# Attention on one core: one burst of sums for the steps of 384, 256 and 128 queries, and at most two pieces of the maxima beside a unit

### Which function is being tuned?

```python
scores = jnp.einsum('bhqd,bhkd->bhqk', q, k) * scale
scores = jnp.where(causal[None, None], scores, -jnp.inf)
probs = jax.nn.softmax(scores / TEMP, axis=-1)
...
probs = probs * gate
out = jnp.einsum('bhqk,bhkd->bhqd', probs, v)
```

### What was edited?

The steps of 384, 256 and 128 queries (1, 2, 3 and 9, 10, 11) become one set, where the step of 384 had been a set by itself; a group has 8 sets in place of 10. The sums of a set are issued after the scores of the next, so those of step 0 and step 8 now come behind the scores of steps 3 and 11. The pieces are dealt out anew, with two fewer in the second half of a group's units, two more in the first, and two fewer beside the last tile of the projection.

```diff
-FIRST_PIECES = {5: 5, 6: 4, 7: 6, 8: 4, 9: 6, 10: 4, 11: 6, 12: 6, 13: 7, 14: 6, 15: 6}
+FIRST_PIECES = {5: 5, 6: 4, 7: 6, 8: 4, 9: 6, 10: 4, 11: 6, 12: 6, 13: 7, 14: 6, 15: 4}
...
-NARROW = [(s, s + 1) for s in range(NSTEP - 1) if STEPS[s][3] + STEPS[s + 1][3] < QUAD]
+NARROW = [(s, s + 1, s + 2) for s in range(NSTEP - 2) if STEPS[s][3] + STEPS[s + 1][3] + STEPS[s + 2][3] <= 6 * P]
 SETS = sorted([(s,) for s in range(NSTEP) if not any(s in t for t in NARROW)] + NARROW)
...
-BESIDE = [2, 1, 2, 1, 3, 2, 1, 1, 2, 1, 2, 2, 2, 2, 2, 2, 2, 2, 3, 3]
+BESIDE = [2, 2, 2, 2, 2, 2, 2, 1, 2, 1, 2, 2, 2, 2, 2, 2, 2, 2, 2, 2]
```

### What did one profiled run look like?

How to read it: one execution, slowest core, us unless ns; L and a number is a source line. 1 busy time by engine, 2 the same in 40 slices (tenths; PEclk the granted TensorE clock), 3 DMA queues, 4 the chain that set the end, 5 groups by cost and what they waited for, 6 DMA issues and landing times. The chain is left out here.

```text
span 1814.6 us, 31217 instructions
## 1 busy us (share of the span) xinstructions
PE 1727.0 (95%) x10436; PEld 933.3 (51%) x10436; DVE 1492.4 (82%) x4738; ACT 951.0 (52%) x1284; POOL 616.1 (34%) x737
## 2 busy tenths in 40 slices
PE   7999899999999999999999999889999999999997
PEld 4555443443434444444434344456666666666665
DVE  7888678888888888888888886488888888888876
ACT  3554466666666666666666666433333333333331
POOL 7767511001020110111101102165555455555443
PEclk9999999999999999999999999899999999999999
DMA  6997644556363545646564542010100000110000
GB/s 196 266 246 200 189 82 71 83 76 106 55 109 69 97 79 80 95 72 96 78 94 79 90 76 56 23 48 1 44 26 23 23 23 23 37 33 23 12 12 35
DMA packets 141807, 141.82 MB, mean 78 GB/s; under 512 B 52710, under 2 KB 106086, under 8 KB 141670
## 3 DMA queue, kind: packets, MB, share of 16 engines
q1 hardware_dynamic: 141676, 140.17, 37.8%
HBM read 87.89 MB, written 42.99 MB: 72 GB/s over the span
## 5 line engine op out<-in xcount | busy, mean ns | idle before, releaser
L370 DVE CUSTOM_DVE_ANT_0 masked<-mx,future 128x512 bf16<-128x512 f32 (+3 forms) x1464 | 733.7, 552 | 124.0 <-PE mx L342 116.4
L1141 ACT ACTIVATE pt<-st 128x1024 f32<-128x1024 f32 (+2 forms) x640 | 581.9, 940 | 316.3 <-PE st L1052 214.4
L1499 PE MATMUL psum<-hold,xqT 128*128 128x352 f32 x1024 | 318.6, 465 | 13.4 <-DVE h L1747 6.4
L1068 PE MATMUL oo<-pt,vg 128*32 128x512 f32 (+3 forms) x3072 | 314.0, 496 | 0.4 <-ACT pt L1141 0.4
L1049 PE MATMUL st<-hold 99*128 99x512 bf16 (+3 forms) x1152 | 296.9, 328 | 0.9
L342 PE MATMUL mx<-hold 96*128 96x512 bf16 (+3 forms) x1080 | 281.6, 329 | 16.9 <-DVE mneg L370 11.4
L1499 PEld LDWEIGHTS psum<-hold,xqT 128*128 128x128 f32 x1024 | 191.1, 192 | 115.5 <-DVE hold L1706 8.4
L342 PEld LDWEIGHTS mx<-hold 96*128 96x128 bf16 x1080 | 89.9, 97 | 236.0 <-DVE mneg L370 167.7
L391 POOL CAST mparts<-mneg 128x32 bf16<-128x32 f32 x32 | 6.7, 209 | 557.5 <-DVE mneg L379 546.6
L1052 PE MATMUL st<-identb,future 128*128 128x128 bf16 x1024 | 195.6, 220 | 0.0
L1522 PE MATMUL psum<-hold,hT 128*128 128x256 f32 (+1 forms) x768 | 188.7, 387 | 0.0
(11 more groups left out here) (132 smaller groups left out, 2154.7 us busy)
## 6 DMA issues: line engine op xcount, KB each, us to landing
hold<-qk_parts SPq DMA_DIRECT2D x288, 128.0 KB, 6.4
qk_parts<-parts SPq DMA_DIRECT2D x128, 192.0 KB, 3.1
attn<-in_x SPq DMA_DIRECT2D x16, 512.0 KB, 5.9
v_gated<-vp SPq DMA_DIRECT2D x16, 512.0 KB, 4.6
vraw<-v_gated SPq DMA_DIRECT2D x32, 256.0 KB, 5.0
attn<-oT SPq DMA_DIRECT2D x256, 32.0 KB
rs<-inverse_sums SPq DMA_DIRECT2D x32, 256.0 KB
hold<-in_x SPq DMA_DIRECT2D x16, 512.0 KB, 4.2
```

Source lines behind the costliest of these rows:

```text
L370: dve.tensor_tensor_reduce(out=env["masked"][:, bank_of(e), at:at + w], in0=bank[:, at:at + w], in1=mask, scale=-1.0, scalar=-MASKED, op0= ...
L1068: mm = pe.matmul(OO[32 * j:32 * j + 32, at:at + w], vg[:, G % VRING, kt, 32 * j:32 * j + 32], pt[:, s % RING, j, 0:w], start=(kt == 0), st ...
L1141: act.activation(pt[:, s % RING, heads[0]:heads[-1] + 1, 0:w], unit(u), ACT.Exp, scale=EXP_SCALE).then_inc(exp_done, 1)
L1499: mm = pe.matmul(psum[:, bank + part, 0:HALF], xqT[:, k, t * P:(t + 1) * P], w[:, k, part * HALF:(part + 1) * HALF], start=(k == 0), stop= ...
```

### How long did it take before?

| | before |
|---|---|
| median of 3 runs | 1821.26 us (1819.35 to 1822.94) |
| profiled execution: time, span | 1816.45 us, 1814.6 us |
| TensorE busy over the span | 1727.0 us, 95% |
| VectorE busy | 1492.4 us, 82% |
| ScalarE busy | 951.0 us, 52% |
| matmuls of the sums, L1068 | x3072, 314.0 us busy, mean 496 ns |
| matmuls of the pieces, L342, from `hold` | x1080, 281.6 us busy; idle before them 16.9 us, of it 11.4 until VectorE's maxima |
| VectorE's maxima, L370 | x1464, 733.7 us busy; idle before them 124.0 us, of it 116.4 until the pieces |

### What happened to the run time?

| | before | changed |
|---|---|---|
| median of 4 runs each | 1820.3 us (1817.79 to 1822.94) | 1801.12 us (1799.68 to 1803.8) |
| ratio | | 0.99, 95% interval 0.9886 to 0.9913 |
| profiled execution: time, span | 1816.45, 1814.6 us | 1803.8, 1802.0 us |

What follows compares the result with a forecast made beforehand. TensorE was taken to bound the attention loop. From 1821.3 us, 15.4 us of burst edges and about 1 us of net waits, 16.3 in all, were taken off to give 1805 us, range 1796 to 1815.

Steps and rivals of the forecast that it cites:

- A joined burst saves 0.24 us: Sums in TensorE's attention loop: 0.09 us entry plus 0.15 fixed per burst; 2 x 0.24 us x 32 groups = 15.4 us go.
- Three banks should take up that lag: Units 2 to 5: eight pieces take TensorE about 4.6 us, VectorE 5 to 5.8; PSUM banks absorb it, little to spare.
- I let these two cancel, but for about 1 us gained: Tighter units 2 to 5 against units 18 and 19, each losing a third piece and a few tenths' wait a group.
- It is all but back to back, so a cost inside its stream lengthens the span: Attention loop, 500 to 700 us: TensorE is busy 196.21 of 200 us, so costs in its stream add to the time.
- The strongest way to the other side: Bunched pieces: TensorE waits for VectorE 0.75 us more a group, 24 us against 15, ending near 1830 us; slower 0.06.

### Why the prediction came out right, with one step of it wrong

The forecast was 1805 us with a range of 1796 to 1815; measured were 1801.12. It took 15.4 us for 64 burst edges that go, and about 1 us for the waits of TensorE for VectorE, which were said to shrink in one place and grow in another.

The words that the account needs: TensorE works through each of the 32 groups in 20 units (0 to 19) of scores; beside the units it computes the pieces, up to 512 columns each, from which VectorE takes row maxima before the bank of PSUM is free again (there are three); a burst is a run of the matmuls of the sums, and an edge is what it costs to enter or leave one. Joining puts the sums of 384, 256 and 128 queries into one burst, twice a group: once for steps 1, 2 and 3, once for steps 9, 10 and 11. A plain group carries only the attention, and its period is the time from one such group to the next. The account of a plain group (us), from the traces:

| kernel | period | wait-free | waits, units 2 to 5 | units 12, 13 | units 16 to 19 |
|---|---|---|---|---|---|
| before | 28.67 | 27.83 | 0.12 | 0.26 | 0.45 |
| sets joined, old pieces | 28.65 | 27.34 | 0.43 | 0.26 | 0.61 |
| new pieces, old sets | 28.09 | 27.83 | 0.00 | 0.26 | 0.01 |
| the whole change | 28.09 | 27.34 | 0.42 | 0.26 | 0.07 |

"Wait-free" is the period of the kernel in which VectorE reduced half of each piece, once with the old sets and pieces and once with the changed ones; a wait is the gap between two bursts less the same gap in those kernels, with 0.10 us for each entry that one has and the other has not. The waits at units 12 and 13 are the same in all four; they too are gone with half the maxima.

- **The main cause of the 19 us.** The pieces' new order (at most two beside a unit, where units 4, 18 and 19 had three) takes away TensorE's waits for the maxima. With the new order alone, and all ten bursts kept, the kernel took 1802.13 us against 1816.64, and a plain group 28.09 us against 28.67, just as with the whole change. That is 14.5 us (by the interval 12 to 19) against 19.2 (15.8 to 20.8) for the whole change, timed beside another set of runs of before; the two changed kernels themselves are 1.0 us apart. With the joined sets alone it took 1819.67 us, no faster than before. On top of the new order, the joined bursts save 0.49 us a group and cause as much in new waits (0.75 us in place of 0.27); they add nothing that was measured.
- **The edges: right in size.** "A joined burst saves 0.24 us" was read from three bursts. The joined burst holds TensorE for 1.435 us against 0.785 and 0.790, which is 0.14 less, and one entry of 0.10 goes. With VectorE always early, the two kernels differ by 0.49 us a group and by 16.5 us (1781.55 and 1765.07), of which the attention loops of the traces show 13.0. The sums write 32 rows for each head side by side, and the work on either side of them uses all columns; leaving and coming back cost 0.24 us in the traces, whatever stands in between (0.36 us held for 128 columns, 1.435 for 768). The Trainium skill, TensorEngine Tiling (Array Packing), section Key Properties, says that a change of tiling mode drains TensorE. The traces agree in that each burst has a fixed cost, but a burst also goes from bf16 to f32, and no run here tells the two apart.
- **"Three banks should take up that lag": the step that failed.** The forecast was that eight pieces in the units 2 to 5 without a burst among them would make TensorE wait no more than before. The wait there rose from 0.12 to 0.42 us a group; with the new order and the old sets, where a burst stands among the same eight pieces, it is nothing. The forecast gave TensorE about 4.6 us for the eight. From burst to burst, unit work included, they took 3.83 us where VectorE was always early, and 4.26 in the changed kernel, against about 5.0 us of VectorE (an estimate from its distances in the trace: six of 512 columns at 0.61 us, one of 384 at 0.48, four of 128 at 0.21). That is a lag of some 1.2 us, the upper end of the 0.4 to 1.2 that the forecast's own figures leave. VectorE needs 0.61 us from one 512-column piece to the next and TensorE 0.22 for its columns, so a burst between pieces is time in which VectorE catches up; a joined burst is longer than what VectorE has left to do, which runs dry, as its 0.74 us of idle time show in the timeline below, and no burst stands among the next eight pieces, for which it is then late.
- **"I let these two cancel, but for about 1 us gained": right as a sum, by luck.** The wait at units 16 to 19 fell by 0.38 us (from 0.45, where the forecast had said "a few tenths"), that at units 2 to 5 rose by 0.30. 0.08 us in 31 periods would be 2.5 us, an estimate from the plain groups. So the total was near, 16.3 us forecast against 15.8 to 20.8. But neither wait had been worked out as a sum of its own, and one of them was said to be taken up; that they cancel in these traces is luck. And the forecast took the order of the pieces for a side effect, while the saving at the edges was worth nothing without it.
- **The premise.** "It is all but back to back, so a cost inside its stream lengthens the span" did not hold for the order of the pieces before. In that kernel, two edge pairs more (all twelve steps by themselves) lengthened a plain group by 0.06 us and not 0.48, and two fewer shortened it by 0.02. A TensorE that is busy for 98% of a stretch still had 0.83 us of waits in 28.67, and edges and waits stand in for one another.
- **The strongest way to the other side** (1830 us, by 0.75 us more waiting a group) did happen in kind, though not with the whole change: the joined sets with the old order of the pieces raised the waits by 0.47 us, from 0.83 to 1.30.

VectorE in the changed kernel around the joined burst of 605.45 to 606.88 us (timeline; READ_ACCUMULATOR rows left out):

```profile
605.26 0.69 DVE L370 CUSTOM_DVE_ANT_0 masked<-mx,future 128x512 bf16<-128x512 f32 x1
605.87 0.69 DVE L370 CUSTOM_DVE_ANT_0 masked<-mx,future 128x512 bf16<-128x512 f32 x1
...
607.31 0.69 DVE L370 CUSTOM_DVE_ANT_0 masked<-mx,future 128x512 bf16<-128x512 f32 x1 [0.74 <-PE mx L342]
607.97 0.69 DVE L370 CUSTOM_DVE_ANT_0 masked<-mx,future 128x512 bf16<-128x512 f32 x1
```

The other groups moved less. The seven in which VectorE also rounds weights went from 30.11 to 29.81 us. Once in each of them 0.52 us of a wait is new, when VectorE has 0.82 us of a weight's rounding among the maxima:

```profile
418.50 0.60 PE L1049 MATMUL st<-hold 99*128 99x512 bf16 x2
419.62 0.39 PE L342 MATMUL mx<-hold 96*128 96x512 bf16 x1 [0.52 <-DVE mneg L370]
```

In the trace of the changed kernel one more group takes 31.88 us, where before it was 30.17: VectorE waited 1.83 us for the sums to be loaded, against 1.41 before, and with the pieces alone this group took 28.09. That depends on the run, and is part of why the profiled executions differ by 12.6 us and the medians by 19.2; the rest of that difference was not traced, and the kernel before scattered by up to 8.5 us between runs of one batch.

What was not tried: a deal of the pieces that keeps the joined sets and thins out units 2 to 5. By the account up to 0.42 us a group, an estimate of 13 us in all, would be there to win. Nor was the joining of steps 9, 10 and 11 alone, with the new order of the pieces. With steps 1, 2 and 3 joined and step 9 split off, a plain group took 28.27 us, against 28.09 with none joined and 28.09 with both; so the first joining costs 0.18 us and the second saves 0.18, and the second alone should give 27.91 us, an estimate from these three.

### What carries over to other kernels?

Two engines that hand buffers to each other can both have slack and still wait on each other, each in its own stretch: look at the waits by position in the repeating pattern, not at their sum. A saving inside the busier engine's stream counted here only where the other engine wasn't the late one at that point; test it once with the other engine made artificially early, which shows the whole worth of the saving and of the order apart from each other. And when a change has two parts, run each alone: here the forecast's total was right while nearly all of the gain could be had with the part it had counted at 1 us.

### What did the runs show of the hardware?

At a full granted clock (1.00 in the stretch from 400 to 1100 us), a burst of f32 matmuls of 32 rows in four column groups costs TensorE 0.24 to 0.26 us beyond its columns at 0.213 us for 128: 0.10 at the entry, and 0.145 us within it for 8 instructions (0.358 us held for 128 columns, 0.572 for 256, 0.785 for 384), 0.150 for 16 and 0.155 for 24 (1.435 us for 768 columns). The idle time printed beside a matmul understated the loss in the stream: 0.17 where the distance of starts shows 0.32, and 0.22 where it shows 0.39.
